# Segment sums of the attention layer moved into the edge gather, with one maximum per group of 14 edge tiles

## The chip, the cores and the metric

The kernel runs on one core of a Trainium2 chip. The metric is the device time of one execution in microseconds (us). Engines are named as in the profile: PE (TensorE matmul), PEld (its weight loads), DVE (VectorE), ACT (ScalarE), POOL (GpSimd), SP (SyncE, which here only issues DMAs). They run side by side, each its own instructions in order, and meet through semaphores; "slot" below is one turn of an unrolled loop that every engine walks in the same order.

## What is computed

A graph network of two blocks over 3125 nodes of 256 features and 50,000 edges sorted by destination. The change concerns the first block: an attention layer over edges, then a dense layer with six experts.

```python
messages = h_fwd[src] * direction[:, 0:1] + h_rev[src] * direction[:, 1:2]     # 50000 x 64
scores = leaky_relu(einsum('ef,hf->eh', messages, attn_forward[0]), 0.2)       # 4 heads
exp_scores = exp(scores - scores.max(axis=0, keepdims=True))
sum_exp = segment_sum(exp_scores, dst)
norm = exp_scores / (sum_exp[dst] + 1e-10)
outs = [segment_sum(messages * norm[:, hd:hd+1], dst) for hd in range(4)]      # 3125 x 256
x = x + outs                                                                   # then the dense layer
```

Then come the dense layer, two relational graph layers (each with a gather of its own, of rows of `h_table`) and a routed layer of 32 experts, which the change leaves as they are.

## The kernel before

The edges lie in ET = 391 tiles of 128 edges. A table of both projections with the four scores behind each (`gat_table`, 138 columns) is written to DRAM first. The attention layer then has two stages.

**The gather** (slots 0 to 390, one tile each). POOL issues one indirect DMA per tile into a ring of U = 6 buffers (`gat_ring`, L605) and waits in slot i until tile i-6 is used (`m_used`). ACT scales the reverse half (L721), DVE forms the message with its scores in `msg` (L1443). Every fourth slot DVE makes one-hots for the node degrees (`degrees`, L1414 and L1416), which PE multiplies (L941). Up to slot 220, every 16 slots, tables of the edge types are made for the later layers (L1422 and L1431 on DVE, L929 and L936 on PE, L718 on ACT).

**The sums** begin when all messages are there. DVE takes one maximum over all scores (L1454), POOL the maximum over partitions (`partition_all_reduce`, L616), DVE applies the leaky relu and subtracts (L1456 to L1459), ACT takes the exponential (L724). A "long way" (a loop that is right for any input, and runs one dummy turn where the short one will do; L955 to L964, L1476 to L1488) comes next. Then EG = 28 groups of GE = 14 edge tiles: for each of 15 visits (14 tiles, and the last tile of the group before) DVE writes a 128x128 coefficient matrix (L1508: one-hot of the node times the exponential, 4 heads of WN = 32 nodes) into a ring of CS = 24, and PE multiplies it with the messages into one bank (L993). Zero products open and close the bank (L897). ACT copies the sums (L737), PE turns them (L948), DVE divides by the sum of exponentials (`normed`, L1465 to L1467), SP stores 128 rows to `gat_sums` (L493), loads finished tiles of nodes back (L415), and DVE adds them to the resident `x_res` (`add_tiles`, L1500). In group 19 (EARLY - 1) DVE already normalizes the first five node tiles for the dense layer (`norm_group`, L1263 to L1281). The experts' weights are loaded by SP in groups 9 to 13.

**The dense layer** walks NG = 5 groups of 5 node tiles. PE starts each with the router's first product (L1054), then h1, h2 and o products for each of 6 experts (L1014, L1026, L1045); ACT evacuates them, DVE adds the o products to `x_res` (L1548) and normalizes the next group's rows. ACT uses Exp twice in a group and Sqrt once or twice; a change between the two takes an ACT_TABLE_LOAD.

Before all this, and overlapping the first 50 slots of the gather, SP issues zero fills of `sorted_x` and of four `aggr` buffers (`pad_stored`, six DMAs) that SP itself waits for (L481) before the sums.

## Time and profile before

| | before |
|---|---|
| device time, median of 3 runs | 2525.57 us (2518.24 to 2528.0) |
| the profiled execution: its own time | 2524.03 us |
| its span, first to last instruction | 2522.2 us |
| mean granted TensorE clock | 0.83 of full speed |
| PE busy | 1724.2 us, 68% |
| POOL busy | 1279.9 us, 51% |
| DVE busy | 1073.6 us, 43% |
| ACT busy | 672.3 us, 27% |

The span is the profiler's time from the first to the last instruction of one execution; 1.8 us of the execution's own time lie around it. Busy shares are averages over stages with different limits, so the prediction reads them by stage.

### The profile page before, as it was taken

Reading aid. Unit: us, or ns where it says so; the run is one execution under the profiler, and the core shown is the slowest. Engines: PE = TensorE matmul, PEld = TensorE weight load, DVE = VectorE, ACT = ScalarE, POOL = GpSimd, SP = SyncE. Lnnn points to the kernel's source line nnn. Section 1 sums busy time; section 2 is a strip of 40 time slices with the busy share of each in tenths; the row PEclk is TensorE's granted clock in tenths of the full one; section 3 lists DMA queues with packets and bytes.
Section 4 is the critical chain, followed back from the end, with each engine's and each line's share of the span. In section 5 each row is a group of like instructions: output and inputs, shape, how many; then the busy total and the mean of one; then the engine's idle time right before and its main releaser. Section 6 shows DMA issues by size and latency. Waiting matters only on the chain.

```text
span 2522.2 us, 32965 instructions
## 1 busy us (share of the span) xinstructions
PE 1724.2 (68%) x9395; PEld 1395.8 (55%) x9395; DVE 1073.6 (43%) x3686; ACT 672.3 (27%) x1502; POOL 1279.9 (51%) x1330
## 2 busy tenths in 40 slices
PE   3112110002989999999699999989599999998183
PEld 3111110002776676677477777777387778786152
DVE  4444443335992322322333343433334554544343
ACT  2133322221113333323222222222222323322020
POOL 0377777773003200000377777775477777774424
PEclk9555555555999999999898999999899999989596
DMA  4762222220222000000244444443344444443455
GB/s 118 228 198 56 56 56 56 57 56 26 87 76 90 1 11 11 1 11 11 61 124 122 141 130 138 135 128 118 113 128 124 126 127 127 131 121 98 163 166 162
DMA packets 164990, 245.30 MB, mean 97 GB/s; under 512 B 33190, under 2 KB 131244, under 8 KB 164444
## 3 DMA queue, kind: packets, MB, share of 16 engines
q0 software_dynamic: 52544, 137.02, 19.2%
q1 hardware_dynamic: 112284, 106.21, 13.1%
q8 instruction: 91, 1.49, 0.2%
q14 instruction: 71, 0.58, 0.1%
HBM read 188.39 MB, written 54.72 MB: 96 GB/s over the span
## 4 chain that ended last, share of the span: by engine, by line
PE 48%; POOL 16%; DMA 14%; DVE 10%; issue 8%; ACT 2%; SPq 1%; DVEq 0%; POOLq 0%; ACTq 0%
PE bank L1113 17%; POOL region_r L605 12%; PE bank L1173 10%; DMA region_m<-h_table,src_idx 8%; PE bank L1014 5%; PE bank L1045 5%; PE bank L1026 4%; DVE region_b L1508 4%; POOL region_m L605 3%; DMA region_r<-gat_table,src_idx 2%; DMA region_b<-sorted_x 2%; PE bank L1159 1%; POOL sorted_x L667 1%; DVE stats L1263 1%; PE bank L1224 1%
## 5 line engine op out<-in xcount | busy, mean ns | idle before, releaser
L605 POOL DMA_INDIRECT region_m<-h_table,src_idx x782 | 789.4, 1009 | 246.5 <-issue 178.0
L605 POOL DMA_INDIRECT region_r<-gat_table,src_idx x391 | 374.8, 959 | 215.5 <-issue 109.1
L1173 PE MATMUL bank<-region_b,region_m 128*128 128x96 f32 x3128 | 425.7, 287 | 84.8 <-DMA region_m<-h_table,src_idx 78.2
L1173 PEld LDWEIGHTS bank<-region_b,region_m 128*128 128x128 f32 x3128 | 389.8, 198 | 127.9 <-issue 125.9
L1113 PE MATMUL bank<-region_m 128*128 128x256 f32 x1856 | 450.4, 405 | 4.6 <-ACT region_m L815 4.6
L1113 PEld LDWEIGHTS bank<-region_m 128*128 128x128 f32 x1856 | 377.4, 206 | 61.5 <-issue 5.3
L941 PE MATMUL bank<-region_b 128*128 128x25 bf16 x391 | 27.9, 188 | 466.2 <-DVE region_b L1416 466.2
L941 PEld LDWEIGHTS bank<-region_b 128*128 128x128 bf16 x391 | 18.2, 107 | 482.3 <-DVE region_b L1416 442.7
L1443 DVE SCALAR_TENSOR_TENSOR region_m<-region_r,region_b 128x69 f32<-128x69 f32 x391 | 112.7, 290 | 287.9 <-ACT region_b L721 284.0
L721 ACT ACTIVATE region_b<-region_r,region_b 128x69 f32<-128x69 f32 x391 | 137.3, 353 | 364.2 <-DMA region_r<-gat_table,src_idx 364.1
L1644 DVE TENSOR_TENSOR region_m<-region_m 128x256 f32<-128x256 f32 x50 | 21.5, 430 | 483.5 <-DMA region_m<-aggr 483.5
L1678 DVE SCALAR_TENSOR_TENSOR region_b<-iota_n,rel_l,region_a 128x96 f32<-128x96 f32 x782 | 192.8, 311 | 76.0 <-PE bank L1173 52.7
L648 POOL COPY idx<-src_idx 128x1 int32 x2 | 1.1, 560 | 397.0 <-issue 397.0
L847 ACT ACTIVATE region_m<-bank 128x512 f32<-128x512 f32 x224 | 121.0, 592 | 224.1 <-PE bank L1173 224.1
L1548 DVE SCALAR_TENSOR_TENSOR x_res<-bank,wsel,x_res 128x256 f32<-128x256 f32 x150 | 66.7, 480 | 224.9 <-PE bank L1045 224.9
L791 ACT ACTIVATE bank<-zeros 128x512 f32<-128x512 bf16 x240 | 133.9, 592 | 7.6 <-POOLq L639 3.9
L1014 PE MATMUL bank<-region_m 128*128 128x320 f32 x400 | 122.2, 460 | 2.1 <-ACT region_m L749 2.1
L993 PE MATMUL bank<-region_b,region_m 128*65 128x128 f32 x836 | 113.5, 283 | 13.5 <-DVE region_b L1508 8.9
L1026 PE MATMUL bank<-region_m 128*128 128x320 f32 x400 | 113.9, 434 | 7.2 <-ACT region_m L756 7.2
L1045 PE MATMUL bank<-region_m 128*128 128x256 f32 x500 | 112.4, 380 | 1.0 <-DVE x_res L1548 1.0
L1508 DVE SCALAR_TENSOR_TENSOR region_b<-iota_n,region_b,region_m 128x128 f32<-128x128 f32 x418 | 111.8, 344 | 2.1 <-DMA gat_sums<-region_o 2.1
L993 PEld LDWEIGHTS bank<-region_b,region_m 128*65 128x65 f32 x836 | 92.5, 140 | 34.3 <-issue 23.3
(275 smaller groups left out, 2026.0 us busy)
## 6 DMA issues: line engine op xcount, KB each, us to landing
aggr<-region_o SPq DMA_DIRECT2D x4, 3328.0 KB, 28.6
region_m<-aggr SPq DMA_DIRECT2D x100, 128.0 KB
region_m<-h_table,src_idx POOLq DMA_INDIRECT x782, 2.8
sorted_x<-region_o SPq DMA_DIRECT2D x1, 7168.0 KB, 23.3
aggr<-region_m SPq DMA_DIRECT2D x112, 64.0 KB
region_b<-sorted_x SPq DMA_DIRECT2D x56, 128.0 KB, 2.2
sorted_o<-region_a SPq DMA_DIRECT2D x56, 128.0 KB, 1.8
region_m<-h_table SPq DMA_DIRECT2D x50, 128.0 KB, 3.3
```

The source lines that it names most:

```text
L605: pool.indirect_dma_start(out=out, out_offset=None, in_=table, in_offset=bass.IndirectOffsetOnAxis(ap=at, axis=0)).then_inc(done, 16)
L721: act.activation(rev[:, j, :], gat_ring[:, j, C0:T0W], ACT.Copy, scale=dir_e[:, i, 1:2]).then_inc(g0_rev, 1)
L791: return act.activation(bank[i][:, :].rearrange("p (s n) -> p s n", s=2), zeros[:, :].unsqueeze(1).broadcast_to([P, 2, D]), ACT.Copy)
L847: last = act.activation(sT[q % 2][:, k, :, h % 2 * HN:(h % 2 + 1) * HN], bank[h % 2 * 2 + k][:, :].rearrange("p (b n) -> p b n", n=HN), AC ...
L993: pe.matmul(sums_hn[:, :, 0:WN] if back else sums_hn[:, :, bass.ds(first, WN)], msg[:, i, 0:F + 1], coef[:, visit % CS, :].rearrange("p (h ...
L1014: last = pe.matmul(bank[nb][:, 0:HB], ew[e][0][:, k, m * P:(m + 1) * P], xT5[:, k, nb * HB:(nb + 1) * HB], start=(k == 0), stop=(k == 1))
L1026: last = pe.matmul(bank[2 + nb][:, 0:HB], ew[e][1][:, k, m * P:(m + 1) * P], h1T[:, e % 2, k, nb * HB:(nb + 1) * HB], start=(k == 0), stop ...
L1045: last = pe.matmul(o, h2T[:, e % 2, k, j * P:(j + 1) * P], ew[e][2][:, k, :], start=(k == 0), stop=(k == 1))
L1113: last = pe.matmul(out, q_sT[:, k, b, :], basis[l][:, b, k, :], start=(b == 0 and k == 0), stop=(b == B - 1 and k == 1))
L1173: last = pe.matmul(sums[:, :, bass.ds(first, WL)], ring[:, n % RING, k * P:(k + 1) * P], coefs[:, n % CSL, :, :], start=False, stop=False, ...
L1508: v.scalar_tensor_tensor(coef[:, visit % CS, :].rearrange("p (h n) -> p h n", h=HEADS), nodes, rel_b[:, g:g + 1] if back else rel_f[:, i:i ...
L1678: v.scalar_tensor_tensor(coefs[:, n % CSL, :, :], iota_n[:, 0:WL].unsqueeze(1).broadcast_to([P, B, WL]), rel_l[:, i:i + 1], coef_l[l][:, i ...
```

## The change

- The sums run inside the gather's loop, which gets TAIL = 18 more slots. With L the last tile of a group: in slot L DVE sets the ones column, applies the leaky relu to the group's scores and takes a maximum over the group's tiles; PE turns it (slot L+1), DVE reduces and widens it (L+2), PE turns it back (L+3), DVE keeps it in `gm` and subtracts it (L+4), ACT takes the exponential (L+5), DVE writes two coefficient matrices a slot (L+6 to L+13), PE multiplies them one slot later, ACT copies the sums (L+15), PE turns them (L+16), and ACT writes them undivided, with the sum of exponentials and the group's maximum, to `g_out` (`raw_sums`, three ACTIVATEs, L+17). `raw_sums` waits for all six zero fills. The rows in `gat_sums` have 264 columns.
- POOL's `partition_all_reduce` and the maximum over everything are gone. The products for the degrees come one block of four slots later. The ring of coefficient matrices has 16 entries.
- The long way follows after all groups are stored; SP then loads five tiles of sums at a time (`load_sums`), and after the first of these the experts' weights, in three lots with semaphores of their own.
- Division and addition to `x_res` (`sums_shift`, `sums_added`) are done for five tiles at once: for the first group before its `norm_group`, which is no longer early; for the others in the dense layer around expert 2, with an Exp on ACT (`sums_scale`) at expert 4.

```diff
-CS = 24
+CS = 16
+TAIL = 18
-EARLY = 20
 # POOL
-            pool.partition_all_reduce(gmx[:, :], mx[:, :], P, bass.bass_isa.ReduceOp.max).then_inc(gmax_ready, 1)
 # SP, after the groups' stores
+            load_sums(0)
+            load(rw1, a["rw1"].rearrange("(k p) n -> p k n", p=P), ew_loaded[0])
+            load_expert(0)
+            load_sums(1)
+            for e in range(1, X0):
+                load_expert(e)
 # ACT
-            for i in range(ET):
+            for i in range(ET + TAIL):
+                if i < ET:
+                    j = i % U
+                    act.wait_ge(got[j], (i // U + 1) * 16)
...
+                g = group_at(i, 5)
+                if g is not None:
+                    act.wait_ge(ex_in, g + 1)
+                    n = last_tile(g) + 1 - first_tile(g)
+                    act.activation(ex[:, g % 2, 0:n, :], ex[:, g % 2, 0:n, :], ACT.Exp).then_inc(ex_out, 1)
+                g = group_at(i, 15)
+                if g is not None:
+                    act.wait_ge(s_summed, g + 1)
...
+                    act.activation(sumsT, bank[2 + g % 2][0:F + 1, :], ACT.Copy).then_inc(s_copied, 1)
+                g = group_at(i, 17)
+                if g is not None:
+                    act.wait_ge(s_turned, g + 1)
+                    act.wait_ge(pad_stored, 6 * 16)
...
+                    raw_sums(bank[4], gm[:, g % 2, :], g % 2).then_inc(s_out, 1)
...
+                    if e == 4 and g < NG - 1:
+                        sums_scale(g + 1)
 # DVE
+                g = group_at(i, 0)
+                if g is not None:
+                    v.wait_ge(m_used, i + 1)
+                    new = msg[:, GE * g:i + 1, F + 1:MW]
+                    v.memset(msg[:, GE * g:i + 1, F:F + 1], 1.0)
+                    steps.step(v.scalar_tensor_tensor(new, new, 0.2, new, ALU.mult, ALU.max))
...
+                    v.tensor_reduce(mx[:, :], msg[:, first_tile(g):i + 1, F + 1:MW].rearrange("p t h -> p h t"),
+                                    AX.X, ALU.max).then_inc(mx_ready, 1)
...
+                for g, n, e, back in visits_at(i, 6):
+                    visit = first_visit(g) + n
+                    if n == 0:
+                        v.wait_ge(ex_out, g + 1)
+                    if visit >= CS:
+                        v.wait_ge(s_used, visit - CS + 1)
+                    v.scalar_tensor_tensor(
...
-            for g in range(EG):
-                for n, (i, back) in enumerate(visits_of(g)):
...
+            def sums_shift(g):
+                v.wait_ge(s_back[g % 2], 16 * (g // 2 + 1))
+                v.tensor_tensor(eps5[:, :, :], glr[:, :].unsqueeze(1).broadcast_to([P, G, HEADS]),
+                                g_in5[g % 2][:, :, HEADS * (F + 1):SUM_W], ALU.subtract).then_inc(eps_in, 1)
+
+            def sums_added(g):
+                sums = g_in5[g % 2]
+                v.wait_ge(eps_out, g + 1)
+                steps.step(v.tensor_scalar(eps5[:, :, :], eps5[:, :, :], 1.0, 1e-10, ALU.max, ALU.mult))
+                steps.step(v.tensor_tensor(eps5[:, :, :], eps5[:, :, :], sums[:, :, HEADS * F:HEADS * (F + 1)], ALU.add))
+                steps.step(v.reciprocal(eps5[:, :, :], eps5[:, :, :]))
+                values = sums[:, :, 0:HEADS * F].rearrange("p t (h f) -> p t h f", f=F)
+                steps.step(v.tensor_tensor(values, values, eps5[:, :, :].unsqueeze(3).broadcast_to([P, G, HEADS, F]),
+                                           ALU.mult))
+                xs = x_res[:, g * G:(g + 1) * G, :]
+                v.tensor_tensor(xs, xs, sums[:, :, 0:D], ALU.add).then_inc(s_added, 1)
+                v.wait_ge(s_added, g + 1)
+
+            sums_shift(0)
+            sums_added(0)
+            norm_group(0, NG, roots.next())
...
+                    if e == 2 and g < NG - 1:
+                        sums_shift(g + 1)
                     o_read(e)
+                    if e == 2 and g < NG - 1:
+                        sums_added(g + 1)
```

## Rows read from the trace of the kernel before

**Rows 1.** Windows: busy us and instructions of each engine, clock, DMA, per stage.
```profile
105.00:595.20 490.20, 62.38 (x535) 46.61 (x535) 201.64 (x624) 142.78 (x399) 368.96 (x385) 0.50 0.30 88
595.20:759.40 164.20, 133.72 (x1024) 108.16 (x1025) 149.37 (x555) 22.66 (x36) 1.96 (x1) 0.90 0.21 65
759.40:1230.00 470.60, 441.12 (x1769) 327.07 (x1767) 136.33 (x482) 156.54 (x305) 36.08 (x34) 0.97 0.06 20
```

The five pairs of numbers are PE, PEld, DVE, ACT and POOL; then the granted clock, the DMA share and GB/s.

**Rows 2.** Timeline in the gather: start, us, engine, line, work, idle before.
```profile
228.06 0.69 DVE L1414 TENSOR_TENSOR region_b<-iota_n,region_b 128x512 bf16<-128x512 f32 x1
228.66 0.26 DVE L1416 TENSOR_TENSOR region_b<-iota_n,region_b 128x100 bf16<-128x100 f32 x1
228.68 1.05 POOL L605 DMA_INDIRECT region_r<-gat_table,src_idx  x1 [0.30 <-issue]
...
591.80 0.94 POOL L605 DMA_INDIRECT region_r<-gat_table,src_idx  x1 [0.30 <-issue]
...
594.91 0.29 DVE L1443 SCALAR_TENSOR_TENSOR region_m<-region_r,region_b 128x69 f32<-128x69 f32 x1 [1.16 <-ACT region_b L721]
```

**Rows 3.** Groups of instructions of DVE, 618 to 759 us.
```profile
L1508 DVE SCALAR_TENSOR_TENSOR region_b<-iota_n,region_b,region_m 128x128 f32<-128x128 f32 x417 | 111.6, 344 | 0.0
L1467 DVE TENSOR_TENSOR region_o<-bank,rden 128x256 f32<-128x256 f32 x26 | 11.0, 424 | 0.9
```

**Rows 4.** Timeline from the long way to the dense layer.
```profile
607.64 0.23 DVE L1473 TENSOR_SCALAR nodes_f<-iota_n 128x128 f32<-128x128 f32 x1 [3.36 <-issue]
...
613.62 0.67 PE L948 MATMUL bank<-ident,region_r 65*128 65x65 f32 x4 [0.94 <-ACT region_r L730]
...
617.61 11.64 DVE L1508 SCALAR_TENSOR_TENSOR region_b<-iota_n,region_b,region_m 128x128 f32<-128x128 f32 x44 [2.07 <-DMA gat_sums<-region_o]
...
713.74 1.72 DVE L1263 BATCH_NORM_STATS2 stats<-x_res 128x6 f32<-128x256 f32 x5
...
716.88 1.70 DVE L1271 TENSOR_SCALAR region_m<-x_res,mv,rstd 128x256 f32<-128x256 f32 x5 [0.20 <-DVE rstd L1281]
...
759.48 2.37 PE L1054 MATMUL bank<-region_m 128*128 128x320 f32 x8
```

**Rows 5.** Window at the start of the sums, columns as in rows 1.
```profile
618.00:621.00 3.00, 2.90 (x14) 2.91 (x15) 3.00 (x12) 0.00 (x0) 0.00 (x0) 0.50 0.04 8
```

**Rows 6.** DMA issues: work, queue, count, KB each, us to landing.
```profile
gat_sums<-region_o SPq DMA_DIRECT2D x30, 128.0 KB, 1.7
...
h_table<-region_b SPq DMA_DIRECT2D x5, 640.0 KB, 3.3
```

**Rows 7.** Waits of SP's queue: total us, times, longest us.
```profile
SPq L481 <- DMA aggr<-region_o: 16.2, 1, 16.2
```

**Rows 8.** Timeline of SP's queue: issues of the zero fills of aggr.
```profile
88.78 50.57 SPq L415 DMA_DIRECT2D aggr<-region_o  x4
```

**Rows 9.** Window of line L1443 alone: DVE busy and messages done.
```profile
0.00:144.60 144.60, 8.54 (x31) 0.70 0.64 198
```

**Rows 10.** Timeline: ACT in slot 31 of the gather.
```profile
145.48 0.35 ACT L721 ACTIVATE region_b<-region_r,region_b 128x69 f32<-128x69 f32 x1 [1.15 <-DMA region_r<-gat_table,src_idx]
```

**Rows 11.** Timeline of POOL and DVE in the first graph layer's gather.
```profile
1399.00 3.29 DVE L1678 SCALAR_TENSOR_TENSOR region_b<-iota_n,rel_l,region_a 128x96 f32<-128x96 f32 x14
1399.88 0.95 POOL L605 DMA_INDIRECT region_m<-h_table,src_idx  x1 [0.31 <-issue]
1401.13 1.98 POOL L605 DMA_INDIRECT region_m<-h_table,src_idx  x1 [0.30 <-issue]
```

**Rows 12.** Timeline in the dense layer.
```profile
768.75 1.28 ACT L765 ACT_TABLE_LOAD   x1
...
770.74 2.42 PE L1014 MATMUL bank<-region_m 128*128 128x320 f32 x8 [0.42 <-ACT region_m L749]
...
783.49 1.22 PE L1075 MATMUL bank<-eb,region_m 6*128 6x256 f32 x2 [2.66 <-DVE x_res L1544]
...
902.25 0.88 DVE L1548 SCALAR_TENSOR_TENSOR x_res<-bank,wsel,x_res 128x256 f32<-128x256 f32 x2 [9.86 <-PE bank L1045]
```

More of the change, by code:

```diff
@@ L68, in visits_of, with last_tile, first_tile, group_at @@
     return back + [(i, False) for i in range(GE * g, min(GE * g + GE, ET))]
+def last_tile(g):
+    return min(GE * g + GE, ET) - 1
+def first_tile(g):
+    return max(GE * g - 1, 0)
+def group_at(slot, late):
+    for g in range(EG):
+        if last_tile(g) + late == slot:
+            return g
+    return None
+def visits_at(slot, late):
+    for g in range(EG):
+        n = 2 * (slot - late - last_tile(g))
+        if 0 <= n < GE + 1:
+            return [(g, m, i, back) for m, (i, back) in enumerate(visits_of(g)) if n <= m < n + 2]
+    return []
 def tiles_after(g):
@@ L370, in build @@
         b_got = [sem(f"b_got{j}") for j in range(4)]
-        b_stored = [sem(f"b_stored{j}") for j in range(4)]
+        b_stored = h1_stored
         dve_step, pool_step = map(sem, ("dve_step", "pool_step"))
@@ L728, in _ @@
+            tiles, edges = long_way(act)
+            act.wait_ge(s_stored, 16 * EG)
             with act.Fori(0, tiles) as t:
+                with act.Fori(0, edges) as i:
+                    hold(act, l_exin, t * ET + (i + 1))
+                    act.activation(long_ex, long_ex, ACT.Exp).then_inc(l_exout, 1)
                 hold(act, l_summed, t + 1)
-                act.activation(sumsT[:, 0, :], bank[0][0:F + 1, :], ACT.Copy).then_inc(l_copied, 1)
-            hold(act, l_turned, tiles)
@@ L733, in _ @@
[L733 to L741 removed]
+                act.activation(sumsT, bank[0][0:F + 1, :], ACT.Copy).then_inc(l_copied, 1)
@@ L743, in _, with sums_scale @@
+                hold(act, l_turned, t + 1)
+                hold(act, l_stored, t * 16 + 16)
+                raw_sums(bank[2], glr[:, :], 0).then_inc(l_out, 1)
+            def sums_scale(g):
+                act.wait_ge(eps_in, g + 1)
+                act.activation(eps5[:, :, :], eps5[:, :, :], ACT.Exp).then_inc(eps_out, 1)
+            sums_scale(0)
+            std_group(roots.next())
+            copy_turned(NG, 4)
             act.wait_ge(small0_loaded, small_loads * 16)
@@ L922, in _, with turn_sums, window_of @@
             zero_product(bank[5], NT, True)
+            def turn_sums(src, dst):
+                for h in range(HEADS):
+                    last = pe.transpose(dst[:, h * (F + 1):(h + 1) * (F + 1)], src[:, h * P:(h + 1) * P],
+                                        ident[0:F + 1, 0:F + 1])
+                return last
+            places = [pe.alloc_register(f"place{r}") for r in range(2 * 4)]
+            def window_of(table, i, last):
+                if i % 4 == 0:
+                    pe.load(places[i // 4 % 2 * 4:i // 4 % 2 * 4 + 4], table[0:1, i:i + 4])
+                w = pe.snap(places[i % 8])
+                return nc.s_assert_within(w, 0, last, skip_runtime_bounds_check_because="clamped on VectorE")
             pe.wait_ge(types_loaded, type_loads * 16)
-            for i in range(ET):
+            for i in range(ET + TAIL):
                 c = chunk_at(i, 4)
@@ L952, in _ @@
-            pe.wait_ge(windows_done, 1)
+                if i % 4 == 0 and 1 <= i // 4 <= (ET + 3) // 4:
+                    k = i // 4 - 1
+                    pe.wait_ge(deg_in, k + 1)
+                    for j in range(4 * k, min(4 * k + 4, ET)):
+                        last = pe.matmul(bank[5][:, 0:NT], lane_oh[:, k % 2, j % 4, :], tile_oh[:, k % 2, j % 4, :],
+                                         start=False, stop=(j == ET - 1), skip_group_check=True)
+                    last.then_inc(deg_used, 1)
@@ new lines, in _ @@
+                for g, n, e, back in visits_at(i, 7):
+                    sums = bank[2 + g % 2][0:F + 1, :]
+                    sums_hn = sums.rearrange("p (h n) -> p h n", h=HEADS)
+                    if n == 0:
+                        if g == 0:
+                            pe.wait_ge(windows_done, 2)
+                        if g >= 2:
+                            pe.wait_ge(s_copied, g - 1)
+                        zero_product(sums, SW, True)
+                    visit = first_visit(g) + n
+                    first = 0 if back else window_of(w_i, e, P - WN)
+                    pe.wait_ge(s_coef, visit + 1)
+                    pe.matmul(sums_hn[:, :, 0:WN] if back else sums_hn[:, :, bass.ds(first, WN)],
+                              msg[:, e, 0:F + 1], coef[:, visit % CS, :].rearrange("p (h n) -> p h n", h=HEADS),
+                              start=False, stop=False, skip_group_check=True).then_inc(s_used, 1)
+                    if n == len(visits_of(g)) - 1:
+                        zero_product(sums, SW, False).then_inc(s_summed, 1)
@@ L1435, in _ @@
             steps.step(v.tensor_copy(et_f, et_i))
-            for i in range(ET):
+            nodes = iota_n[:, 0:WN].unsqueeze(1).broadcast_to([P, HEADS, WN])
+            group_m = gmx[0:HEADS, 0:1]
+            for i in range(ET + TAIL):
                 j = i % U
```

297 lines of the change are left out of this document (132 added, 165 removed).

## The prediction

> **What bounds the kernel now.** I read the windows by stage first, then the timeline inside the gather, then the groups of instructions and the timeline of the sums. The windows [rows 1] show three stages in a row with three limits. From 105 to 595.2 us the edge gather runs at POOL's pace: POOL is busy 369.0 of 490.2 us, and the timeline [rows 2] shows that this is all it can do: an indirect DMA takes 0.94 us of POOL and 0.30 us pass to the next issue, so a tile costs 1.25 us. DVE is busy 201.6 us of this stage and PE 62.4. From 595.2 to 759.4 us the sums run, and there DVE is the limit (149.4 of 164.2 us) while POOL does nothing. From 759.4 us the dense layer is PE's (441.1 of 470.6 us). So the change puts a stage bound by DVE under a stage bound by POOL; at stake are the 164 us between the last message and the first dense product.
>
> The sum is made against the profiled execution, 2524.0 us (span 2522.2 and 1.8 around it); the median of the runs is 1.5 us higher, and I give the same number for both.
>
> **1. What goes from the end: 164.3 us.** From 595.2 (the last message, 594.91 + 0.29 [rows 2]) to 759.48 (the first L1054 [rows 4]).
>
> **2. What stands there instead: 36.7 us.** A chain without overlap, since the last group's sums start only when the last tile is there:
> - the maximum of the last group: two turns on PE, some eight small DVE operations and one Exp. A message of 69 columns takes DVE 0.29 [rows 2], four small turns take PE 0.67 [rows 4]; with the semaphores between, estimate 2.8 us;
> - 14 coefficient matrices. 44 took 11.64 us [rows 4], 0.26 each, so 3.7, and 0.6 for PE's last product and the closing zero product: 4.3;
> - copy, four turns (0.67 [rows 4]) and three ACTIVATEs, four ACT operations at 0.35 or a little more [rows 10]: 2.2; the store, 1.7 to land [rows 6] and the issue: 2.2;
> - the long way. It runs from 607.64 to 617.61 [rows 4], 10.0 us with its own store; its first DVE steps can now run ahead: 9.0;
> - the load of five tiles of sums: the nearest transfer, 640 KB, lands in 3.3 us [rows 6]; 3.7 with the issue;
> - division and addition: one multiply and one add over 1280 columns. L1508 takes 0.344 us for 128 columns and L1467 0.424 for 256 [rows 3], and the mean of L1271 in [rows 4] is 0.34 a tile of 256, so at 1.2 ns a column 1.5 us each; with three small steps, shift and Exp 4.3;
> - `norm_group`, which was early and is now on the path: from 713.74 to 718.58 [rows 4] it takes 4.9; ten turns by the 0.67 of four, and three copies, 3.3.
>
> In all 2.8 + 4.3 + 2.2 + 2.2 + 9.0 + 3.7 + 4.3 + 4.9 + 3.3 = 36.7. The dense layer starts 127.6 us earlier if the gather is not stretched. I allow 8 us either way.
>
> **3. Weights.** They were loaded long before; now rw1 and expert 0 are queued behind the first sums. With the sums that is 1.5 MB, 8 us at the rate of [rows 6] (640 KB in 3.3 us), while 16 us pass between the issue of that load and PE's first use; experts 1 and 2 and the next sums follow in 11 us more, and PE wants expert 1 some 7 us after its start. Cost nothing; if the queue is slower, up to 5 us.
>
> **4. The dense layer: +1.6 us.** PE's wait of 2.66 us behind the last `add_tiles` [rows 12] goes. PE now comes in cold: after an idle stretch the granted clock was 0.50 (1.2 GHz) in the first 3 us of the sums [rows 5], though 0.90 over that stage [rows 1]. I charge 3 us. `sums_scale` in groups 1 to 3 puts an Exp between two Sqrt, so a table load of 1.28 us delays ACT in the middle of an expert; the load at 768.75 cost PE 0.42 us [rows 12], so 1.3 in three groups. (The second load falls where ACT waits for DVE.) DVE's 3.7 us of `sums_added` fit into the 9.86 us for which it waits for PE after each expert [rows 12]. Sum: -2.7 + 3.0 + 1.3.
>
> The Trainium skill ("ScalarE: Activation LUTs", What ACT_TABLE_LOAD costs) counts 1.28 us and a drain of 1.38 more for a switch of tables. By the page this term would be some 4 us larger.
>
> **5. The zero fills: +10 us.** `raw_sums` of group 0 stands in slot 30 of ACT and waits for all six fills. 31 messages are done by 144.6 us [rows 9], so ACT would reach that wait there. SP's last issue ends at 88.78 + 50.57 = 139.35 [rows 8], and it waited 16.2 us more for the landing [rows 7]: 155.6. Behind the waiting instruction stand all of ACT's later slots, hence DVE's messages, hence POOL through `m_used`. ACT starts slot 31 at 145.48 now [rows 10], and would at 156.4, 10.9 later. I take it that the six tiles of the ring hide next to nothing of this, and that 1 us comes back as the fills have the DMA to themselves. Bounds: 6 (the ring's slack) and 14.
>
> **6. The gather under a busy DVE: +36 us, the most uncertain term.** The work fits on average: per group DVE gets 15 matrices at 0.26 and about 1.6 us of maxima, 28 x 5.5 = 155 us, on top of 201.6 in 490.2 [rows 1]: 73%. The cross-engine steps are a slot or two apart (1.25 to 2.5 us), each needs under 1 us, and a message ends 3.4 us after its DMA's issue [rows 2], of the 7.5 that six slots give. So no semaphore should bind. But POOL's instruction itself gets longer when DVE is busy at its start. The gather at 228.68 takes 1.05 instead of 0.94 and ends 0.81 after DVE's L1416 [rows 2]; one that starts within a train of 14 L1678 takes 1.98 and ends 0.82 after the train, while the one before it, in the same train, takes 0.95 [rows 11]. So POOL sometimes loses the time until DVE pauses. L1508 is the same operation as L1678. In 8 of 14 slots DVE will do a message and two matrices, 0.75 us, in two of these eight also the one-hots, 0.86 more [rows 2], longer than a slot. Lower bound: no loss beyond today's, 0. Upper: 0.4 us in each of 224 visiting slots, half of a plain slot's train, 90. I take 0.15 us a slot (34) and 2 for the maxima, nearer the lower end, since a plain slot's train ends about when the next gather starts.
>
> The Trainium skill ("SBUF — State Buffer", Who interferes with whom) says that a DVE instruction with two SBUF inputs shares a read interface with GpSimd and that whoever starts first keeps it, but infers that descriptor generation is not hit by it. By the inference term 6 is 0, which is rival B; the row at 228.68 speaks against it.
>
> **Sum:** -127.6 + 1.6 + 10 + 36 = -80, so 2444 us.
>
> **Rivals.**
> - A, the forecast (50%): as above, term 6 between 20 and 60: 2428 to 2468.
> - B, POOL is hardly touched (20%): -127.6 + 1.6 + 10 + 5 = -111, 2413, with bounds 2405 to 2428. For it: gathers now run at 0.94 with the message under them [rows 2]. Against: [rows 11].
> - C, POOL is held in most visiting slots (19%): term 6 at 60 to 105, 2468 to 2513. For it: trains that run on into the next slot, as in [rows 11]; against: a late gather leaves DVE idle, which ends the train.
> - D, slower (4%): the same lock feeding on itself, POOL waiting for the train's end in every visiting slot. The gather must grow by 116 us to eat the gain, 0.52 us in each of 224 slots. At 0.7 us it is 157 us, 2565. The one long wait in [rows 11] is 1.03, so it is possible; it needs a DVE without pauses, and DVE has 27% of them.
> - E, the tail is 20 us longer by late weights and the long way (4%): 2464, within A's range.
> - F, the change brings nothing (3%): a semaphore of the new chain binds in each group, so that 14 slots take 4 us longer: 28 x 4 = 112, instead of 36: 2520.
>
> **Range and chances.** The unknown bounds are term 6 (0 to 90), term 2 (8 either way) and term 5 (6 to 14). 2410 to 2494 leaves out part of B, the upper part of C, and D and F, some 2 in 10. A change under 0.5% (12.6 us) can't be told from none here: faster 0.92 (A, B, E, nearly all of C), same 0.04 (F and the edge of C), slower 0.04 (D).
>
> **What would show it.** The last L605 on `gat_table` at about 592 + 10 + 36 = 638 us against 591.8 [rows 2]; under B at 607, under C beyond 660. A mean of that L605 of about 1.05 us. ACT waiting once, 11 us, for a DMA of `aggr` near 145 us. The first L1054 some 37 us after the last message. DVE busy over 70% between 160 us and the gather's end. The dense layer within 3 us of its 470, the stages behind it unchanged. The prediction would be wrong if ACT or PE, in order, waited in each group for something that I take to be ready (the closing product in slot L+14 for the copy in L+15 is the tightest pair), or if DVE's trains stop POOL for longer than a slot.

## The result, and the profile after

| | before | after |
|---|---|---|
| device time, median of 4 runs on one chip | 2524.6 us (2518.24 to 2528.0) | 2422.15 us (2417.76 to 2427.46) |
| the profiled execution | 2524.03 us | 2427.46 us (span 2425.6) |
| ratio | | 0.9596, 95% interval 0.9578 to 0.9614 |

The change takes 102 us off. I had predicted 2444 with a range from 2410 to 2494: the time lies in the range, 22 us under the likeliest value, and inside what I had given to rival B; it lies 6 us under the 2428 at which the forecast proper, A, began. The profiled execution of after is the slowest of its four, so its trace shows only 96.6 us of the gain.

The windows by stage, which answer to [rows 1] (columns as there):

```profile
105.00:610.20 505.20, 283.26 (x1542) 190.05 (x1540) 330.49 (x1235) 170.88 (x529) 373.52 (x383) 0.63 0.33 90
610.20:652.20 42.00, 15.15 (x65) 10.28 (x64) 16.39 (x59) 6.82 (x20) 0.00 (x0) 0.54 0.44 139
652.20:1123.00 470.80, 444.95 (x1765) 328.19 (x1765) 150.16 (x497) 164.48 (x315) 36.23 (x34) 0.97 0.07 22
```

The stage that was DVE's for 164.2 us is now 42.0 us long, a chain in which no engine is busy half of the time. Its work has gone up one row, where DVE has 330.5 busy us instead of 201.6, and the stage is still POOL's. It grew by 15 us.

In the timeline of the gather and the tail stand the two places where that row got longer, the end of the gather, and the steps of the tail:

```profile
152.22 0.38 ACT L756 ACTIVATE region_o<-bank 128x256 f32<-128x256 f32 x1 [10.89 <-DMA aggr<-region_o]
153.04 0.29 DVE L1529 SCALAR_TENSOR_TENSOR region_m<-region_r,region_b 128x69 f32<-128x69 f32 x1 [11.24 <-ACT region_b L772]
153.60 1.15 POOL L649 DMA_INDIRECT region_r<-gat_table,src_idx  x1 [10.06 <-DVE region_m L1529]
...
176.87 0.69 DVE L1497 TENSOR_TENSOR region_b<-iota_n,region_b 128x512 bf16<-128x512 f32 x1
176.94 1.43 POOL L649 DMA_INDIRECT region_r<-gat_table,src_idx  x1 [0.30 <-issue]
177.47 0.26 DVE L1499 TENSOR_TENSOR region_b<-iota_n,region_b 128x100 bf16<-128x100 f32 x1
...
606.68 0.95 POOL L649 DMA_INDIRECT region_r<-gat_table,src_idx  x1 [0.30 <-issue]
...
609.94 0.29 DVE L1529 SCALAR_TENSOR_TENSOR region_m<-region_r,region_b 128x69 f32<-128x69 f32 x1 [0.77 <-ACT region_b L772]
...
614.18 0.38 ACT L756 ACTIVATE region_o<-bank 128x256 f32<-128x256 f32 x1 [0.79 <-PE bank L997]
...
614.61 0.25 ACT L778 ACTIVATE region_a<-region_a 128x56 f32<-128x56 f32 x1
614.90 3.76 DVE L1571 SCALAR_TENSOR_TENSOR region_a<-iota_n,region_b,region_a 128x128 f32<-128x128 f32 x14 [1.34 <-ACT region_a L778]
615.30 5.46 PE L1058 MATMUL bank<-region_a,region_m 128*65 128x128 f32 x28 [0.73 <-DVE region_a L1571]
621.02 0.59 ACT L784 ACTIVATE region_a<-bank 65x512 f32<-65x512 f32 x1 [6.16 <-PE bank L969]
625.05 0.21 ACT L798 ACTIVATE region_a<-region_a 128x4 f32<-128x4 f32 x1 [2.34 <-DMA gat_sums<-region_o]
635.07 0.40 SPq L451 DMA_DIRECT2D region_b<-gat_sums  x1
639.32 0.18 DVE L1601 TENSOR_TENSOR eps<-glr,region_b 128x20 f32<-128x20 f32 x1 [12.75 <-DMA region_b<-gat_sums]
643.57 1.73 DVE L1348 BATCH_NORM_STATS2 stats<-x_res 128x6 f32<-128x256 f32 x5
652.25 4.60 PE L1137 MATMUL bank<-region_m 128*128 128x320 f32 x8 [1.54 <-ACT region_m L743]
```

The first three rows are one wait handed from engine to engine: ACT stood 10.89 us for the last zero fill of `aggr`, DVE 11.24 for ACT's next half message, POOL 10.06 for the ring. The next three are the other cost: a gather that starts 0.07 us after a one-hot takes 1.43 us instead of 0.94. The last gather's issue comes at 606.68 instead of 591.80 [rows 2]. From 609.94 on the rows are the steps of the tail, to be held against the list of term 2.

POOL's groups of instructions, first the gather's before, then both after:

```profile
L605 POOL DMA_INDIRECT region_r<-gat_table,src_idx x391 | 374.8, 959 | 215.5 <-issue 109.1 <-DMA gat_table<-region_b 70.1 <-DVE region_m L1443 36.4
```

```profile
L649 POOL DMA_INDIRECT region_m<-h_table,src_idx x782 | 793.3, 1014 | 245.5 <-issue 175.2 <-PE bank L1258 70.4
L649 POOL DMA_INDIRECT region_r<-gat_table,src_idx x391 | 381.4, 975 | 224.1 <-issue 93.3 <-DMA gat_table<-region_b 68.0 <-DVE region_m L1529 62.8
```

I had said that the gather's mean would be 1050 ns; it went from 959 to 975. Two more of my signs did not come: the first dense product stands 42 us behind the last message, not 37, and DVE is busy 302.0 of the 446.7 us from 160 us to the last gather's issue, 68% and not over 70%. Term 6, the busy DVE that holds POOL, is there, and far smaller than the 36 us that I gave it. That is what most of the experiments are about.

### The profile page after: what moved, and what is told of

Its sections match the earlier page's. It is cut to its first block, busy times and chain, and to the rows that moved or that the text cites. A ratio compares the mean times of both kernels' runs of the same rounds, so it can differ in the third digit from the quotient of the medians.

```text
span 2425.6 us, 33455 instructions
## 1 busy us (share of the span) xinstructions
PE 1835.2 (76%) x9451; PEld 1450.5 (60%) x9451; DVE 1084.8 (45%) x3822; ACT 693.3 (29%) x1628; POOL 1288.5 (53%) x1329
## 4 chain that ended last, share of the span: by engine, by line
PE 47%; DMA 19%; POOL 13%; DVE 7%; issue 7%; ACT 3%; SPq 2%; DVEq 0%; POOLq 0%; ACTq 0%
PE bank L1198 16%; PE bank L1258 9%; DMA region_m<-h_table,src_idx 7%; POOL region_r L649 6%; POOL region_m L649 6%; DMA region_r<-gat_table,src_idx 5%; PE bank L1097 5%; PE bank L1128 5%; PE bank L1109 4%; SPq L451 2%; DMA region_b<-sorted_x 2%; PE bank L1244 1%; DMA aggr<-region_o 1%; DVE region_b L1497 1%; POOL sorted_x L707 1%
## 5 line engine op out<-in xcount | busy, mean ns | idle before, releaser
L649 POOL DMA_INDIRECT region_r<-gat_table,src_idx x391 | 381.4, 975 | 224.1 <-issue 93.3
L1058 PE MATMUL bank<-region_a,region_m 128*65 128x128 f32 x836 | 197.4, 391 | 38.6 <-DVE region_a L1571 31.5
L1058 PEld LDWEIGHTS bank<-region_a,region_m 128*65 128x65 f32 x836 | 134.1, 196 | 94.2 <-issue 63.6
L1571 DVE SCALAR_TENSOR_TENSOR region_a<-iota_n,region_b,region_a 128x128 f32<-128x128 f32 x418 | 127.3, 344 | 1.3 <-ACT region_a L778 1.3
```

Source lines behind the costliest of these rows:

```text
L649: pool.indirect_dma_start(out=out, out_offset=None, in_=table, in_offset=bass.IndirectOffsetOnAxis(ap=at, axis=0)).then_inc(done, 16)
L1058: pe.matmul(sums_hn[:, :, 0:WN] if back else sums_hn[:, :, bass.ds(first, WN)], msg[:, e, 0:F + 1], coef[:, visit % CS, :].rearrange("p (h ...
L1571: v.scalar_tensor_tensor(coef[:, visit % CS, :].rearrange("p (h n) -> p h n", h=HEADS), nodes, rel_b[:, g:g + 1] if back else rel_f[:, e:e ...
```

## The experiments

The most exact measure of the gather is, in each trace, the time from the issue of its seventh tile to the issue of the last, since both rows are single instructions of POOL. The ten kernels of the experiments stand here with before and after (tail: from the last message's end to the first dense product; dense: from there to POOL's first index copy behind the dense layer):

| kernel | seventh to last issue | gather, us | tail, us | dense, us | median, us | ratio to before (95%) |
|---|---|---|---|---|---|---|
| before | 105.32 to 591.80 | 486.5 | 164.3 | 472.3 | 2524.6 | |
| after | 102.63 to 606.68 | 504.1 | 42.0 | 475.4 | 2422.15 | 0.9596 (0.9578 to 0.9614) |
| e1_control | 102.83 to 606.91 | 504.1 | 42.6 | 476.3 | 2424.4 | 0.9607 (0.958 to 0.9634) |
| e2_pads | 104.34 to 597.21 | 492.9 | 42.6 | 475.5 | 2412.59 | 0.9577 (0.954 to 0.9613) |
| e3_train | 102.02 to 633.73 | 531.7 | 42.1 | 475.7 | 2451.6 | 0.9718 (0.9693 to 0.9744) |
| e4_psum | 102.65 to 599.09 | 496.4 | 42.2 | 475.3 | 2418.47 | 0.9589 (0.9552 to 0.9625) |
| e5_train_psum | 101.78 to 612.12 | 510.3 | 41.9 | 480.2 | 2432.55 | 0.9633 (0.9614 to 0.9651) |
| e6_warm | 102.20 to 606.09 | 503.9 | 39.1 | 476.9 | 2423.94 | 0.9597 (0.9561 to 0.9634) |
| e7_table | 101.88 to 605.29 | 503.4 | 40.9 | 471.8 | 2419.78 | 0.9586 (0.9565 to 0.9608) |
| e8_all | 101.68 to 588.20 | 486.5 | 38.9 | 470.9 | 2403.47 | 0.9516 (0.9499 to 0.9534) |
| e9_onehot | 103.83 to 596.16 | 492.3 | 39.7 | 471.7 | 2407.32 | 0.9542 (0.9515 to 0.9569) |
| e10_best | 103.72 to 590.82 | 487.1 | 37.9 | 467.3 | 2399.41 | 0.9503 (0.9482 to 0.9524) |

The medians of one kernel (after and e1_control) differ by 2 us and its executions by 10 us and more (those of e6_warm by 20), so edits of a few us are judged by the trace. The dense layer of e5_train_psum is the longest: its granted clock stayed at 0.50 (1.2 GHz) for the first 12.2 us, and why it did so in this execution is open.

**e1_control: after, once more**

> The changed kernel as it is, a second time, to tell what belongs to the kernel and what to one execution. Expected: 2422 us, the last gather issue near 606.7, the first dense product near 652, the two graph layers between 1054 us (as in the trace of the kernel before) and 1060 us (as in the first trace after). If the graph layers again take 1060, the change costs 5 us there; if they take 1055, the 5 us were that execution's.

The gather is the same to 0.1 us. The windows of both graph layers in this trace and in that of the next kernel (columns as in [rows 1]), which differ in nothing there, first e1_control:

```profile
1155.00:2216.00 1061.00, 952.14 (x5333) 813.25 (x5332) 442.18 (x1574) 304.52 (x654) 778.68 (x772) 0.92 0.44 126
```

and e2_pads:

```profile
1145.00:2200.00 1055.00, 945.72 (x5337) 806.76 (x5337) 442.91 (x1575) 304.58 (x654) 772.83 (x770) 0.93 0.44 127
```

The same code takes 1061 us at a mean granted clock of 0.92 and 1055 at 0.93. So the 1060 of the first trace after against 1054 before need not come from the change, though the control repeated them. That the clock makes the difference is not shown: from the first gather of `h_table` to the last, code that all twelve kernels share, the traces take 1068 to 1076 us, and among them stand the kernel before with 1072.1 us at a clock of 0.93 and e6_warm with 1070.3 at 0.92.

**e2_pads: the zero fills read a tile of their own**

```diff
+        pad_z = sb("pad_z", [P, SUM_W])
-            load(gat_sums[N:N + P, :], g_out[:, 0, :], pad_stored)
+            load(gat_sums[N:N + P, :], pad_z[:, :], pad_stored)
...
-                    act.wait_ge(pad_stored, 6 * 16)
                     if g >= 2:
                         act.wait_ge(s_stored, 16 * (g - 1))
-            v.memset(g_out[:, 0, :], 0.0).then_inc(pad_zeroed, 1)
+            v.memset(pad_z[:, :], 0.0).then_inc(pad_zeroed, 1)
```

> The zero fills read a tile of their own instead of g_out, so ACT needs no wait for them before the first raw sums; everything else stays. Theory (term 5 stands): the 11 us wait of ACT near 141 to 152 us goes and the last gather issue comes at 596.5 (+-1.5) instead of 606.7, so 2412. Rival (the ring or the DMA queues would have cost that time anyway): last gather issue no earlier than 603, time within 3 us of the control. Under the theory what is left of the gather's stretch against the kernel before, 591.8 with a start 2.7 us earlier, is all that a busy DVE costs POOL: some 7 us.

492.9 us instead of 504.1: 11.2 us, all of the wait and nothing hidden by the ring. Term 5 stands. What is left against the 486.5 of before, 6.4 us, is all that the sums cost POOL: that is the true size of term 6. The edit of e4_psum gives back 7.6 us alone and 6.4 on top of this one (e8_all), so its size is known to about 1 us.

**e3_train: one train of 15 matrices instead of eight of two**

```diff
-                for g, n, e, back in visits_at(i, 6):
+                for g, n, e, back in train_at(i, 6):   # DVE only: all 15 in slot L+6
```

> DVE writes all 15 coefficient matrices of a group in one train (3.9 us) behind one message instead of two behind each of eight messages; PE's order and the amount of work are unchanged. Theory L (POOL's gather is held until DVE pauses, as my term 6 took it from the 1.98 us gather): each of 28 trains holds a gather for 1.5 to 3 us, single gathers of 2.5 to 4 us in the trace, last gather issue 40 to 80 us later than the control's, 2465 to 2500. Theory S (a held gather waits for the DVE instruction under way and not for the train): no gather over 1.8 us, mean within 0.02 of 0.975, and the last issue within 10 us of the control's; what it grows by is then idle time of POOL that ends with DVE's message (the six ring tiles give 4.1 us of slack against a train of 3.9).

The gather is 27.6 us longer than the control's, between the two theories and with the signature of the first: gathers of 2 to 3.2 us. The timeline of DVE and POOL around one train:

```profile
345.05 4.02 DVE L1578 SCALAR_TENSOR_TENSOR region_a<-iota_n,region_b,region_a 128x128 f32<-128x128 f32 x15
345.66 1.08 POOL L656 DMA_INDIRECT region_r<-gat_table,src_idx  x1 [0.30 <-issue]
347.04 2.93 POOL L656 DMA_INDIRECT region_r<-gat_table,src_idx  x1 [0.30 <-issue]
...
348.99 0.49 DVE L1536 SCALAR_TENSOR_TENSOR region_m<-region_r,region_b 128x69 f32<-128x69 f32 x2
349.40 0.68 DVE L1504 TENSOR_TENSOR region_b<-iota_n,region_b 128x512 bf16<-128x512 f32 x1
```

The train ends at 349.07 and the gather at 349.97, 0.90 later. DVE does not pause there: two messages and one-hots, which read two SBUF inputs as well, follow without a gap (last two rows), and the gather gets through beside them. Of the 25 trains between 165 and 632 us, 12 hold a gather like that (2.14 to 3.18 us, 11 of them ending 0.81 to 0.91 after the train's end). In the other 13 the gathers within the train pass at 0.94 to 0.98, and only one that starts near its end is held, 1.28 to 1.87. So theory L is right that a gather can be held to the end of a train, though not that it takes a pause of DVE to free it; theory S is wrong (gathers over 1.8 us do occur); and both missed that most gathers slip through: of the 65 that start within the 25 trains, 40 take under 1.2 us. In the train shown, one passed at 1.08 before the next was caught. As in [rows 11], where the first passed at 0.95 and the second took 1.98.

**e4_psum: the exponentials lie in PSUM**

```diff
-        ex = region_a[:, at + CS * P + SW:at + CS * P + SW + 2 * (GE + 1) * HEADS].rearrange(
-            "p (s t h) -> p s t h", s=2, h=HEADS)
+        ex = bank[6][:, 128:128 + 2 * (GE + 1) * HEADS].rearrange("p (s t h) -> p s t h", s=2, h=HEADS)
```

> The exponentials of a group lie in PSUM instead of SBUF, so the coefficient matrices have one tensor input in SBUF instead of two; results are unchanged. Theory (the hold comes from two SBUF inputs): the mean of the gather's instruction falls from 0.975 to 0.945 to 0.955, no gather over 1.2 us in the slots with matrices, last gather issue 5 to 8 us earlier than the control's. Rival (any DVE instruction holds it, or the hold comes from the messages and one-hots alone): mean and last issue within 2 us of the control's. A PSUM operand may make a matrix slower than its 0.26 us pitch; by up to 0.05 us that stays hidden under POOL.

7.6 us shorter than the control (496.4), as expected, and the mean falls from 976 to 957. POOL's group of instructions:

```profile
L648 POOL DMA_INDIRECT region_r<-gat_table,src_idx x391 | 374.3, 957 | 223.6 <-issue 91.4 <-DMA gat_table<-region_b 68.1 <-DVE region_m L1528 64.0
```

That is the 959 of the kernel before: with one tensor input in SBUF, the 418 matrices cost POOL nothing that can be seen. What holds POOL here is the matrices' second SBUF input, not a busy DVE. One gather missed the forecast of none over 1.2 us in slots with matrices: at 231.51 it took 1.67, started with the one-hots and with the table of edge types behind them.

**e5_train_psum: both at once**

> Both edits at once: the train of 15 matrices, with the exponentials in PSUM. Theory (POOL is held by DVE instructions with two SBUF inputs, until their unbroken train ends): the 27 us of the train vanish, the last gather issue is within 3 us of 599 (that of the kernel with the exponentials in PSUM alone), no gather over 1.7 us, though DVE still runs 4 us without a pause 28 times. Rival (a DVE without pauses holds POOL whatever its operands, and the PSUM operand only made the matrices a little different): gathers of 2 to 3 us remain and the last issue is at 620 or later.

The timeline of the same stretch of a group:

```profile
354.62 3.95 DVE L1577 SCALAR_TENSOR_TENSOR region_a<-iota_n,region_b,bank 128x128 f32<-128x128 f32 x15
...
355.65 0.94 POOL L655 DMA_INDIRECT region_r<-gat_table,src_idx  x1 [0.30 <-issue]
356.90 0.94 POOL L655 DMA_INDIRECT region_r<-gat_table,src_idx  x1 [0.30 <-issue]
358.15 0.95 POOL L655 DMA_INDIRECT region_r<-gat_table,src_idx  x1 [0.31 <-issue]
```

Three gathers run at full pace inside a train of 3.95 us, and so in all 25 trains between 165 and 612 us: none that starts inside one takes over 0.95. The theory holds for the train. Its number was wrong: the gather is 13.9 us longer than with two matrices a slot (510.3 against 496.4), not within 3. Behind each train the messages and one-hots that had to wait, which do have two SBUF inputs, run without a pause and hold the next gathers (19 over 1.2 us, and one of 2.18 where I had said none over 1.7); so a train is still worse than pairs.

**e6_warm: products of zeros in the tail**

```diff
+                if ET - 1 <= i < ET + 6:
+                    dummies(1)               # one zero_product(bank[0], 512 columns)
...
+            dummies(4)
             hold(pe, l_out, tiles + 1)
+            dummies(28)
             turn_group(NG, False, 4)
```

> Products of zeros keep PE at work in the tail, where it idles: one in each of seven slots around the last maxima, 4 ahead of the long way, 28 while the sums are loaded, divided and normalised (they fit the idle stretches at half clock). Theory (the cold clock is what the tail and the first dense products lose): the first eight dense products take 2.4 to 3.0 us instead of 4.60, the 28 products of the last group less than 5.46, together 2 to 4 us, so 2419. Rival (such products do not raise the clock, or they stand in the way): first dense products still 4.6 and the tail 0 to 3 us longer.

The tail is 39.1 us, 3.5 less than the control's. Rows of PE's timeline:

```profile
615.29 3.32 PE L1064 MATMUL bank<-region_a,region_m 128*65 128x128 f32 x22 [0.16 <-DVE region_a L1579]
...
628.32 8.71 PE L969 MATMUL bank<-zeros 128*128 128x512 bf16 x32
644.70 2.40 PE L962 MATMUL bank<-ident,region_m 128*128 128x128 f32 x10 [7.67 <-DVE region_m L1364]
648.64 4.11 PE L1145 MATMUL bank<-region_m 128*128 128x320 f32 x8 [1.54 <-ACT region_m L743]
```

The last group's products go at 0.15 us each instead of 0.195 (5.46 for 28), and wait for DVE now. But behind 7.67 idle us the first dense products took 4.11 us, mostly at half clock again, so that half of the theory was not reached with 28. The time itself (2423.94) tells nothing at this size.

**e7_table: the Exp of the next group's sums behind the gap's Exp**

```diff
                 act.activation(gate[:, :, 1:2], gate[:, :, 0:1], ACT.Exp).then_inc(f_gapexp, 1)
+                if g < NG - 1:
+                    sums_scale(g + 1)
...
-                    if e == 4 and g < NG - 1:
-                        sums_scale(g + 1)
```

> The Exp of the next group's sums stands right behind the gap's Exp instead of between two Sqrt, and DVE's shift before it; four groups of table loads less by two loads in groups 1 and 2. Theory (term 4: a table load in an expert costs PE 0.4 each): the dense layer, from the first product to POOL's index copy, 0.8 to 1.5 us shorter than the control's, nothing that the time can tell. Rival: PE's order hides them, no change; or the earlier shift delays the gating and costs 1 us.

The dense layer is 471.8 us, 4.5 under the control's, more than the range. Only part of it is idle time behind table loads: ACT's table loads there fall from 16 to 10 (my count in the expectation was too low). The group of the h2 products shows what they cost PE, first e1_control, then e7_table:

```profile
L1109 PE MATMUL bank<-region_m 128*128 128x320 f32 x400 | 113.6, 434 | 2.8 <-ACT region_m L826 2.8
```

```profile
L1109 PE MATMUL bank<-region_m 128*128 128x320 f32 x400 | 112.8, 433 | 1.6 <-ACT region_m L826 1.6
```

1.2 us less idle time, three times 0.4, which is the 1.3 of term 4. Another 1.5 is clock: in the control one group took 94.4 us at a granted clock of 0.96 where two others took 92.9 at 0.98; in e7_table the three groups from the second on took 92.2 each at 0.98, as in the kernel before. 1.0 lies in the first group and belongs to the control's execution: there PE waited 1.41 us for DVE's gating and the group took 95.4, in after 0.41 and 94.4, as in e7_table. What remains, 0.8 us in three groups, is not resolved. So the edit is worth about 3.5 us, and the four groups behind the first take 377.4 us, what they took in the kernel before.

**e8_all: the four edits together**

> Own source for the zero fills, exponentials in PSUM, the zero products in the tail and the moved Exp, all in one kernel. If the effects add: last gather issue 606.9 - 10 - 8 = 589, so at least as early as the 591.8 of the kernel before, and 2424 - 10 - 8 - 3 - 1 = 2402 us, ratio to the kernel before 0.951. If the hold and the fills overlap, or the zero products do nothing, 2406.

The edits are those of e2, e4, e6 and e7. In the gather they add to within 1.3 us (11.2 + 7.6 alone, 17.5 together). POOL's group of instructions:

```profile
L649 POOL DMA_INDIRECT region_r<-gat_table,src_idx x391 | 375.3, 960 | 212.2 <-issue 93.0 <-DMA gat_table<-region_b 67.7 <-DVE region_m L1536 51.5
```

The gather takes 486.5 us, to 0.1 the time that it took before the sums were moved into it, and the whole 2403.47 us, 19 to 21 under after.

**e9_onehot: one-hots with one SBUF tensor**

```diff
-                v.tensor_tensor(lane_oh[:, k % 2, 0:n, :], iota_n[:, 0:P].unsqueeze(1).broadcast_to([P, n, P]),
-                                lane_f[:, 4 * k:4 * k + n].unsqueeze(2).broadcast_to([P, n, P]), ALU.is_equal)
+                for j in range(n):
+                    v.tensor_scalar(lane_oh[:, k % 2, j, :], iota_n[:, 0:P], lane_f[:, 4 * k + j:4 * k + j + 1],
+                                    None, ALU.is_equal)
                 # tile_oh in the same way
```

> All four edits as before, and the one-hots for the degrees are made tile by tile with one SBUF tensor and a scalar per partition (eight instructions for four tiles) instead of two instructions with two SBUF tensors each. Theory (only two SBUF inputs hold POOL; what is left of the holds in the kernel with all four edits comes from one-hots and messages): the gather's mean falls from 0.960 to 0.945 to 0.952, last gather issue 1.5 to 5 us earlier against the first gather's start (486.5 us there), nothing over 1.2. Rival (the scalar form on SBUF data takes POOL's access as well, in a faster mode of its own): mean unchanged or higher, 0.96 to 1.0, last issue up to 10 us later.

A miss in the number: the mean is 961 ns where I had said 945 to 952, and the last issue came later, both within what the rival had said. The mechanism is half right. No gather over 1.2 us is a one-hot's any more; the seven there are (1.31 to 1.55) all start in or just before another instruction with two SBUF inputs, the table of edge types. In the timeline:

```profile
307.88 0.87 DVE L1505 TENSOR_SCALAR region_b<-iota_n,region_b 128x128 bf16<-128x128 f32 x4
308.66 0.78 DVE L1508 TENSOR_SCALAR region_b<-iota_n,region_b 128x25 bf16<-128x25 f32 x4
...
309.75 0.68 DVE L1514 TENSOR_TENSOR region_m<-region_m,iota_n 128x512 f32<-128x512 f32 x1
```

```profile
308.48 0.94 POOL L649 DMA_INDIRECT region_r<-gat_table,src_idx  x1 [0.30 <-issue]
309.72 1.53 POOL L649 DMA_INDIRECT region_r<-gat_table,src_idx  x1 [0.30 <-issue]
```

The first gather runs under the scalar one-hots at 0.94, the second meets the tensor form and takes 1.53. But the scalar form is not free of POOL either:

```profile
180.10 0.87 DVE L1505 TENSOR_SCALAR region_b<-iota_n,region_b 128x128 bf16<-128x128 f32 x4
180.74 1.05 POOL L649 DMA_INDIRECT region_r<-gat_table,src_idx  x1 [0.30 <-issue]
180.89 0.90 DVE L1508 TENSOR_SCALAR region_b<-iota_n,region_b 128x25 bf16<-128x25 f32 x4
```

From 165 us on, 85 gathers start within a one-hot of L1505; they take 962 ns on average and 25 of them over 0.96 us, up to 1.08 (with the tensor form, in e8_all: 80, 992 ns, 40 over 0.96). And DVE is held in its turn: of the 691 scalar one-hots from there on, 182 took over 0.3 us instead of 0.21 to 0.30, every one of them beside a gather, and the 128 of them that are L1508's ended within 0.03 us of that gather's end. So the rival, that the scalar form on SBUF data takes POOL's access as well, has the trace on its side; the hold on POOL is only shorter. The eight instructions take some 1.6 us where the two took 0.9, and the gather as a whole is 5.8 us longer than in e8_all. About 4 of these lie before 165 us, where POOL waited up to 2.22 us for messages; whether that is the longer one-hots or the landing of that execution's transfers I have not separated.

**e10_best: e8_all with 58 zero products, and POOL's root weights after the first gating**

```diff
-            dummies(28)
+            dummies(58)
 # POOL
             pool.wait_ge(basis_loaded, 4 * 16)
+            pool.wait_ge(f_w, 1)
```

> All four edits, with 58 instead of 28 zero products ahead of the last turns (they took 8.8 us for 32, and 7.5 us of idle PE stood behind them) and POOL's root weights only from after the first gating. Theory: the first eight dense products take 2.4 to 2.9 us instead of 4.20; DVE's gating in group 0 has no instruction of 30 columns over 0.3 us (0.91 and 1.14 before) and PE waits 0.4 to 1 us less for it; together 2 to 3 us less from the last message to the second dense group, 2401. Rival: PE waits for other things there, under 1 us.

PE's timeline:

```profile
612.77 16.03 PE L969 MATMUL bank<-zeros 128*128 128x512 bf16 x62
629.33 1.32 PE L962 MATMUL bank<-ident,region_m 128*128 128x128 f32 x10 [0.53 <-DVE region_m L1364]
632.18 2.39 PE L1145 MATMUL bank<-region_m 128*128 128x320 f32 x8 [1.54 <-ACT region_m L744]
```

Without an idle stretch ahead of them, the turns take 1.32 us instead of 2.40 and the first eight dense products 2.39 instead of 4.20. The tail loses 0.9 us and the dense layer 3.6 against e8_all. Of these 1.8 are these products and 1.7 the second group, at a granted clock of 1.00 instead of 0.98. DVE's gating was held by POOL in after; in e8_all and then e10_best:

```profile
648.16 0.91 DVE L1693 TENSOR_TENSOR wsel<-wsel,gate 128x30 f32<-128x30 f32 x1
```

```profile
647.52 0.19 DVE L1694 TENSOR_TENSOR wsel<-wsel,gate 128x30 f32<-128x30 f32 x1
```

The hold is gone, as forecast, but PE gains nothing by it, where I had said 0.4 to 1 us: in e8_all it already waited only 0.2 us for the gating.

This is the fastest kernel of the study, 2399.41 us, 0.9503 of before (0.9482 to 0.9524). Its interval overlaps that of e8_all, so its lead is shown by the trace and not by the times.

## Why the prediction was right, term by term

| term | predicted | measured |
|---|---|---|
| 1. removed from the end | -164.3 | -164.3 |
| 2. the new tail | 36.7 | 42.0 |
| 3. weights | 0, up to 5 | 0 |
| 4. dense layer | +1.6 | +3.1 |
| 5. zero fills | +10 | +11.2 |
| 6. gather under a busy DVE | +36 | +6.4 |
| the gather's start | not in the sum | -2.7 |
| sum | -80 | -104.3 |

The sum of the measured terms is the 102 us of the medians within their spread. The profiled execution lost some 7 of them again behind the dense layer, where the code is unchanged and the twelve traces differ by 9 us (e1_control). The last of the terms is not explained: the seventh tile is issued at 101.7 to 104.3 us in the eleven changed kernels and at 105.32 before.

The range held, but it did so with some luck in the signs: term 6 was 29.6 too large, and 8.0 of this were made good by terms 2, 4 and 5, each too small.

**Term 2, 5.3 too small.** By its own steps, in the timeline above: the maxima 4.7 (2.8), since in three places they stand in line behind older work that I had not counted: 0.6 behind the last one-hots on DVE, 0.5 behind a zero product and the degrees' products on PE, and 1.0 on ACT, where the last Exp (614.61) comes after the raw sums of the group before (614.18). Matrices and products 6.1 (4.3): I took DVE's price, 3.76 for 14, but PE, at a mean granted clock of 0.61 from 612 to 622 us, needed 5.46 for the 28 products. Copy, turn and raw sums 1.7 (2.2), store 2.3 (2.2), long way 10.0 (9.0: hardly anything ran ahead), load 4.3 (3.7), division and addition 4.2 (4.3), normalization 4.7 (4.9), turns and copies 4.0 (3.3, half clock again).

**Term 3.** Nobody waited for weights: what PE's first dense products waited for last is ACT's copy (the last row of the timeline), not a transfer, and of PE's waits up to the end of the dense layer none is for a transfer.

**Term 4, 1.5 too small.** The first group came out nearly as summed, 94.4 us instead of 94.9: PE's wait of 2.66 for `add_tiles` went, and the cold clock cost 2.2 in the first eight products (4.60 instead of the 2.37 of [rows 4]), where I had charged 3.0. The step that was mis-sized is `sums_scale` between two Sqrt, 1.3: the four groups behind the first took 381.0 us instead of 377.4, so 3.6, and e7_table, which moves that Exp, has 377.4 again. PE's idle time behind the table loads is nearly what I said, 1.2. The rest I had not seen: some 1.7 by the granted clock of those groups (one at 0.96, and the last at 0.94 instead of 0.95), and 0.7 that stays open. The Trainium skill ("ScalarE: Activation LUTs", What ACT_TABLE_LOAD costs), by whose drain of 1.38 us a switch I had estimated 4 us more, is not borne out here. ACT's timeline in e10_best:

```profile
640.92 0.53 ACT L819 ACTIVATE region_m<-bank,eb 128x320 f32<-128x320 f32 x1 [0.55 <-PE bank L1105]
641.47 1.28 ACT L835 ACT_TABLE_LOAD   x1
642.76 0.23 ACT L835 ACTIVATE lg<-lg 128x30 f32<-128x30 f32 x1
```

The load takes its 1.28 us with no drain before it or behind it. Something new came as well, small: POOL's root weights now fall into the first group's gating and stretch two DVE instructions of 30 columns to 0.91 and 1.14 us.

**Term 5, right,** by the chain of waits and to 1.2 us; that the ring hides nothing of it was right, and the 1 us that I thought would come back did not.

**Term 6 is the step that was mis-sized,** "I take 0.15 us a slot (34) and 2 for the maxima". The mechanism was there, and with trains of DVE long enough it would have cost what I feared: 34 us in e3_train, 27.6 above the 6.4 of the pairs. What I had wrong is how often it strikes, and for how long. I took [rows 11] as what happens to a gather that starts in a train. With pairs, a held gather waits only to the end of a short run of instructions; and even in a train of 4 us most gathers pass (40 of 65 in e3_train). Nor does a held one wait "until DVE pauses": it ended 0.90 us behind the train while DVE went on without a gap. Of 346 gathers from 165 us on, 75 took over 0.96 us and 5 over 1.2, against 47 and none of 339 before. With 0.03 us a slot instead of 0.15 (6.7 in all, a value fitted afterwards) the sum would have been -127.6 + 1.6 + 10 + 6.7 = -109.

Rival B had the size and not the reason, that POOL is hardly touched by such instructions. The Trainium skill ("SBUF — State Buffer", Who interferes with whom) states that a DVE instruction with two SBUF inputs contends through the shared read interface with a GpSimd instruction that reads SBUF, and that one with at most one SBUF input, outside DVE's 2-port modes, does not. Runs e3, e4 and e5 bear this out for `scalar_tensor_tensor`, with an indirect DMA's issue as the GpSimd side (2.93 us within a train with two, 0.94 with one). e9_onehot shows that one SBUF tensor alone is not enough: the `tensor_scalar` one-hots and the gathers held each other. No trace here shows in which mode they ran. The Trainium skill's inference in the same section, that descriptor generation is spared by `tensor_tensor`, on which I had built rival B, does not hold here: the gather at 176.94 in after took 1.43 us beside one.

## What to carry to other kernels

When work is moved under a stage that GpSimd's DMA issues bound, DVE's busy share is not the price; the operands are. Put one of two SBUF inputs in PSUM (7.6 us here), and keep instructions with two SBUF inputs in short runs (6.4 us in pairs, 34.0 in trains of 15). To rewrite such an instruction in scalar form did not pay: it was held itself and took longer. And before a semaphore is waited for in a slot that used not to wait, look at what earlier, slow transfer it also counts: 11 us here, for a tile of 1 KB per partition.

## What the runs showed of the hardware that I had not expected

- A gather caught in a train of matrices with two SBUF inputs ends 0.8 to 0.9 us after the train, nearly the 0.94 of a free one, though messages with two SBUF inputs follow the train without a gap. What frees it there is open, and so is why the one before it in the same run passes, and why 13 of 25 trains caught none in their middle.
- The hold works both ways: in after, DVE instructions with two SBUF inputs of 30 columns took 0.91 and 1.14 us instead of 0.19 beside POOL's tensor_tensor of 1.07 and 1.32 us, and in e9_onehot the scalar one-hots of 25 columns took up to 0.49 us instead of 0.23 beside a gather.
- PE's granted clock fell back to half (1.2 GHz) within 7.67 us of idle time even though 8.7 us of products stood before it. Products of zeros are enough to bring it up and hold it there (2.4 GHz): the tail's mean was 0.54 in after, 0.76 in e8_all and 0.87 in e10_best.
